# Tokens of the next group turned by VectorE and DRAM, GpSimd's finish in other pieces, and the last out products by head

**Profiler page.** How to read it: one execution, slowest core, us unless ns; L and a number is a source line. 1 busy time by engine, 2 the same in 40 slices (tenths; PEclk the granted TensorE clock), 3 DMA queues, 4 the chain that set the end, 5 groups by cost and what they waited for, 6 DMA issues and landing times.

```text
span 1966.8 us, 34603 instructions
## 1 busy us (share of the span) xinstructions
PE 1947.5 (99%) x10824; PEld 1694.3 (86%) x10824; DVE 1441.6 (73%) x3390; ACT 1283.4 (65%) x2975; POOL 422.4 (21%) x247
## 2 busy tenths in 40 slices
PE   8999999999999999999999999999999999999997
PEld 7888888888888888888888888888888888888886
DVE  6888877777766766766877667676687776677676
ACT  5777756666666666666666666666666666666564
POOL 1111101211531211122251121111235112211113
PEclk9999999999999999999999999999999999999999
DMA  5654364433754344444465543444446444443433
GB/s 188 188 150 147 114 177 126 123 108 110 231 157 123 116 118 120 126 135 123 119 209 153 137 124 101 120 131 123 134 125 208 138 124 137 122 115 114 136 103 97
DMA packets 215247, 267.86 MB, mean 136 GB/s; under 512 B 14529, under 2 KB 177905, under 8 KB 215153
## 3 DMA queue, kind: packets, MB, share of 16 engines
q1 hardware_dynamic: 210992, 253.05, 45.1%
q0 software_dynamic: 4160, 13.63, 2.1%
HBM read 175.01 MB, written 91.62 MB: 136 GB/s over the span
## 4 chain that ended last, share of the span: by engine, by line
PE 96%; DVE 2%; ACT 1%; DMA 1%; issue 0%; SPq 0%; DVEq 0%; POOL 0%; ACTq 0%
PE q_ps L357 12%; PE q_ps L359 12%; PE q_ps L358 12%; PE o_ps L359 6%; PE o_ps L357 6%; PE o_ps L358 6%; PE k_ps L357 6%; PE k_ps L358 6%; PE k_ps L359 6%; PE z_ps L357 4%; PE z_ps L359 4%; PE z_ps L358 3%; PE scores_ps L357 3%; PE scores_ps L359 3%; PE scores_ps L358 3%; PE k_ps L434 1%
## 5 line engine op out<-in xcount | busy, mean ns | idle before, releaser
L659 ACT ACTIVATE probs<-probs,least 128x128 f32<-128x128 f32 (+3 forms) x512 | 282.7, 553 | 236.3 <-DVE least L1118 233.9
L357 PE MATMUL q_ps<-wv_hi,xT_hi 128*128 128x256 f32 x1016 | 297.6, 293 | 0.0
L359 PE MATMUL q_ps<-wv_hi,xT_lo 128*128 128x256 f32 x1016 | 287.5, 283 | 0.0
L358 PE MATMUL q_ps<-wv_lo,xT_hi 128*128 128x256 f32 x1016 | 287.3, 283 | 0.0
L740 POOL TENSOR_TENSOR wo_lo<-raw_qk,wo_hi 128x1024 fp32r<-128x1024 f32 x32 | 76.8, 2400 | 933.6 <-ACT wo_hi L581 907.3
L740 POOL TENSOR_TENSOR wqk_lo<-raw_qk,wqk_hi 128x1024 fp32r<-128x1024 f32 x64 | 161.9, 2530 | 498.9 <-ACT wqk_hi L573 489.8
L1077 DVE TENSOR_TENSOR pT_lo<-turned,pT_hi 128x512 fp32r<-128x512 f32 x254 | 190.1, 781 | 79.7 <-ACT pT_hi L641 79.6
L675 ACT ACTIVATE probs<-probs,rowinv 128x128 f32<-128x128 f32 (+3 forms) x512 | 245.0, 555 | 0.5 <-DVE rowinv L1128 0.5
L1097 DVE STREAM_TRANSPOSE turned<-probs 128x128 f32<-128x128 f32 x762 | 235.5, 369 | 0.0
L1118 DVE CUSTOM_DVE_ANT_0 probs<-scores_ps,mask 128x128 f32<-128x128 f32 (+3 forms) x512 | 224.0, 486 | 6.7 <-issue 0.2
L357 PE MATMUL q_ps<-xT_hi,wqk_hi 128*128 128x512 f32 x512 | 206.6, 404 | 0.4 <-DVE v_lo L908 0.2
(11 more groups left out here) (154 smaller groups left out, 4493.0 us busy)
## 6 DMA issues: line engine op xcount, KB each, us to landing
turned_rows<-turned SPq DMA_DIRECT2D x127, 640.0 KB, 2.9
turned<-turned_rows SPq DMA_DIRECT2D x508, 160.0 KB, 3.3
raw_qk<-in_L_attn_W_Q_dram SPq DMA_DIRECT2D x64, 256.0 KB, 3.9
raw_qk<-in_L_attn_W_K_dram SPq DMA_DIRECT2D x64, 256.0 KB, 4.4
raw_v<-in_L_attn_W_V_dram SPq DMA_DIRECT2D x32, 512.0 KB, 5.2
raw_qk<-in_L_attn_W_O_dram SPq DMA_DIRECT2D x32, 512.0 KB, 5.0
xn<-in_L_attn_x_dram SPq DMA_DIRECT2D x9, 1024.0 KB, 9.2
gate<-in_L_attn_x_dram SPq DMA_DIRECT2D x6, 1024.0 KB, 8.2
```

What stands on the lines that cost most here:

```text
L357: nc.tensor.matmul(ps, left_hi, right_hi, start=first, stop=False, skip_group_check=True)
L358: nc.tensor.matmul(ps, left_hi, right_lo, start=False, stop=False, skip_group_check=True)
L359: return nc.tensor.matmul(ps, left_lo, right_hi, start=False, stop=last, skip_group_check=True)
L659: e = nc.scalar.activation(probs[:, cols], probs[:, cols], ACT.Exp, bias=least[:, i:i + 1], scale=-1.0, accum_out=rowsum[:, i:i + 1])
```

**Starting point.**

| what | value |
|---|---|
| median of 3 runs | 1972.76 us (1968.98 to 1974.34) |
| the profiled execution | 1968.62 us, its span 1966.8 us |
| TensorE (PE) busy | 1947.5 us, 99% |
| VectorE (DVE) busy | 1441.6 us, 73% |
| ScalarE (ACT) busy | 1283.4 us, 65% |
| GpSimd (POOL) busy | 422.4 us, 21% |
| chain that ended last | PE 96%, DVE 2%, ACT 1%, DMA 1% |
| DMA | 267.86 MB, mean 136 GB/s |

**Task.**

```python
xn = _layernorm(x, axis=-1)                      # x: 8 batches, 512 tokens, 512 wide; float32
q = jnp.einsum('bpd,hde->bphe', xn, W_Q) + b_Q   # 16 heads of 128; k and v likewise
scores = jnp.einsum('bqhe,bkhe->bhqk', q, k) / ATTN_SCALE
attn = jax.nn.softmax(jnp.where(causal, scores, IGNORE), axis=-1)
z = jnp.einsum('bkhe,bhqk->bqhe', v, attn)
s = jnp.einsum('bqhe,hed->bqd', z, W_O) + b_O
g = _silu(_L0_ffn_ref(xn, ffn_weight, ffn_bias)) # fp8 quantise and dequantise, product, bias
out = x + s * g
```

**Modification.** In `stage_of` pairs of groups 0 to 2 VectorE normalises the next group's tokens two tiles at a time (`stage_x`), turns their blocks of 32 into `xres`, and SyncE stores that to DRAM and loads it back turned into `xn` (`turn_x`); in the last pair of a group ScalarE and VectorE split straight from there, and TensorE has no `front` in it. The pairs with a stage are written out instead of looped. The loads of the group after that wait for the last remainder (`xT_lo_done`). GpSimd finishes two tiles in the last pair of a group, and four, one and one in the next pair. In the last pair of all, unit 2 makes its out products by head: head 0 of both tiles, then head 1.

```diff
     ffn_rows = ffn_w.rearrange("(t p) d -> p t d", p=P)
+    x_staged_rows = nc.dram_tensor("x_staged_rows", [P, 2 * D], F32).ap()
     turned_rows = nc.dram_tensor("turned_rows", [P, QB * PT_BLOCKS * B], F32).ap()
...
         last_o_ps = [*o_ps, q_ps, k_ps]
+        x_staging = xres[:].rearrange("p s d -> p (s d)").rearrange("p (q t k c) -> p q t k c", q=QB, t=2, k=KT)
+        def staged_x(b, t):
+            half = xn[:, b * TT + t // 2 * 2:b * TT + t // 2 * 2 + 2, :].rearrange("p s d -> p (s d)")
+            return half.rearrange("p (a t k c) -> p t a k c", a=QB, t=2, k=KT)[:, t % 2]
         z_blocks = z_ps[:].rearrange("p (i a c) -> p a i c", a=QB, c=B)
...
         first_loaded = [sem(f"first_loaded{t}") for t in range(TT)]
+        x_staged, x_stored, x_back = sem("x_staged"), sem("x_stored"), sem("x_back")
         stats_loaded = [sem(f"stats_loaded{slot}") for slot in range(2)]
...
                 pair(n, early=True)
-            with eng.Fori(FFN_PAIR + 1, HP - 1) as n:
-                pair(n, twice=True)
+            for n in range(FFN_PAIR + 1, HP - 1):
+                pair(n, twice=True, stage=stage_of(n))
             for group in range(GROUPS - 1):
...
                 pair(start + 1)
-                with eng.Fori(start + 2, start + HP - 1) as n:
-                    pair(n)
+                if group == GROUPS - 2:
+                    with eng.Fori(start + 2, start + HP - 1) as n:
+                        pair(n)
+                else:
+                    pair(start + 2)
+                    for n in range(start + 3, start + HP - 1):
+                        pair(n, stage=stage_of(n))
             pair(PAIRS - 1, last=True)
...
             return (n >> 3) * GT
+        def stage_of(n):
+            m = n % HP
+            if n < HP:
+                halves = {4: {3: 0}, 5: {3: 1}, 6: {1: 2, 3: 3}}
+            else:
+                halves = {3: {3: 0}, 4: {3: 1}, 5: {3: 2}, 6: {3: 3}}
+            return (n // HP + 1, halves[m]) if m in halves else None
+        def staged_half(stage, k, place, twice):
+            if stage is None or place != "before k" or k not in stage[1]:
+                return None
+            return stage[0], stage[1][k] // 2, stage[1][k] % 2
...
-            def pair(n, early=False, next_group=None, last=False):
+            def turn_x(group, b, half):
+                count = (group - 1) * 4 + b * 2 + half
+                sp.wait_ge(x_staged, count + 1)
+                sp.wait_ge(x_back, 16 * QB * count)
+                sp.dma_start(x_staged_rows, xres[:].rearrange("p s d -> p (s d)")).then_inc(x_stored, 16)
+                sp.wait_ge(x_stored, 16 * count + 16)
+                for q in range(QB):
+                    rows = x_staged_rows.rearrange("(a k) (b c) -> k a b c", a=QB, b=QB)[:, :, q, :]
+                    tiles = xn[q * B:(q + 1) * B, b * TT + 2 * half:b * TT + 2 * half + 2, :]
+                    sp.dma_start(tiles.rearrange("p s d -> p (s d)"), rows).then_inc(x_back, 16)
+            def pair(n, early=False, next_group=None, last=False, stage=None):
                 coming = [held(sp, head(n + 1, h)) for h in range(2)]
...
                         turn(n, k)
+                    if stage is not None and k in stage[1]:
+                        turn_x(stage[0], stage[1][k] // 2, stage[1][k] % 2)
                     if early and n == 1 and k == 3:
...
                     if next_group is not None and k == 3:
-                        sp.wait_ge(x_turned, next_group * GT + GT)
+                        sp.wait_ge(xT_lo_done, next_group * GT + GT)
                         for b in range(GB):
...
-            def project_out(b, t, count):
-                if not (isinstance(count, int) and count <= 2):
+            def project_out(b, t, count, heads=(0, 1)):
+                if 0 in heads and not (isinstance(count, int) and count <= 2):
                     pe.wait_ge(acc_done, count - 2)
-                for h in range(2):
+                for h in heads:
                     rows = slice(t * P, (t + 1) * P)
...
                                    wo_hi[:, h, :], wo_lo[:, h, :], h == 0, h == 1)
-                last.then_inc(o_made, 1)
+                if 1 in heads:
+                    last.then_inc(o_made, 1)
...
                             pe.wait_ge(wqk_lo_done, n * 2 + 3)
+                            if next_group is not None:
+                                pe.wait_ge(xT_lo_done, next_group * GT + TT)
                         if k == 0:
...
                             pe.wait_ge(wo_lo_done, n + 1)
-                            if next_group is not None:
-                                pe.wait_ge(xT_lo_done, next_group * GT + TT)
                         count = n * 8 + (k - 2) * 2
-                        z_unit = u - 1 if h == 0 else u - 2
+                        z_unit = u - 1 if h == 0 and not (last and k == 2) else u - 2
                         pe.wait_ge(z_lo_done, z_unit + 1)
...
                             pe.wait_ge(xT_lo_done, group_count(n) + GT)
+                        if last and k == 2:
+                            for i in range(2):
+                                project_out(0, i, count + 1 + i, heads=(0,))
+                            pe.wait_ge(z_lo_done, u)
+                            for i in range(2):
+                                project_out(0, i, count + 1 + i, heads=(1,))
+                            return
                         for i in range(2):
...
                         weigh_v(u - 1, pb, ph, owner * 4 + 2 * pb + 2)
-                    if next_group is not None and h == 1:
-                        base = next_group * GT + b * TT
-                        pe.wait_ge(acc_done, n * 8 + 2 * k - 2)
-                        for t in range(2):
-                            front(b, t, base + t + 1)
                     if not (last and k >= 2):
...
                         if k == 2 and next_group is not None:
-                            pe.wait_ge(xT_lo_done, next_group * GT + TT)
+                            pe.wait_ge(xT_lo_done, next_group * GT + 2)
                         pe.wait_ge(qk_lo_done, u * 2 + 3)
                         project_v(1 if k < 2 else 0, h)
-                    if next_group is not None and h == 1:
-                        for t in range(2, TT):
-                            front(b, t, base + t + 1)
                     if h == 0 and not (first and k == 0):
...
                                      ACT.Copy).then_inc(xT_hi_done, 1)
+            def split_staged_x(group, b, tiles):
+                if b == 0:
+                    act.wait_ge(qk_made, group * (HP * 8) - 4)
+                act.wait_ge(quant_step, (group * HP - 1) * 6 + b)
+                act.wait_ge(x_back, (group - 1) * (16 * QB * 4) + (b + 1) * (16 * QB * 2))
+                for t in tiles:
+                    tokens = xT_hi[:, :, b * SEQ + t * P:b * SEQ + (t + 1) * P].rearrange("p k (a c) -> p a k c", a=QB)
+                    nc.scalar.activation(tokens, staged_x(b, t), ACT.Copy).then_inc(xT_hi_done, 1)
...
                         split_wqk(1, n + 1)
+                    if next_group is not None and k == 1:
+                        split_staged_x(next_group, 0, (2, 3, 0, 1))
                     if more:
                         split_qk(1, u + 1, next_head)
-                    front = next_group is not None and h == 1
                     if not begin:
...
                         split_z(u - 1, head(owner, ph), pb, ph)
-                    if front:
-                        act.wait_ge(quant_step, n * 6 + b)
-                        for t in range(2):
-                            split_x(b, t, next_group * GT + b * TT + t + 1)
+                    if next_group is not None and k == 3:
+                        split_staged_x(next_group, 1, (2, 3, 0, 1))
                     if early and n == FFN_PAIR - 1 and k == 3:
                         square_roots(3, slice(GT, TILES))
-                    late = twice
+                    late = twice or next_group is not None
                     if k == 2 and not last and not late:
...
                         split_wqk(0, n + 1)
-                    if front:
-                        for t in range(2, TT):
-                            split_x(b, t, next_group * GT + b * TT + t + 1)
                     if k == 1 and not last:
...
+                pool.wait_ge(x_stored, (group + 1) * (16 * 4))
                 for tile in tiles:
...
                     pool.wait_ge(ffn_quant, 1)
+                if group is not None and not last:
+                    pool.wait_ge(xT_lo_done, (group + 1) * GT + TT)
                 if done_group is not None:
-                    finish(done_group, range(TT, TT + 2))
+                    pool.wait_ge(xT_lo_done, (done_group + 2) * GT)
+                    finish(done_group, range(2, TT + 2))
                 rest_wo(n)
...
                     rest_wqk(1, n + 1)
-                if group is not None and not last:
```

(79 more changed lines are left out.)

**Estimate beforehand.** TensorE was taken to set the pace, busy for all 60.00 us of the stretch with the third group change. The sum 10.0 + 1.2 - 1.0 = 10.2 us saved gave 1962.5 us, range 1956 to 1974.

**Outcome.** The edit hardly moved the run time (+0.31%).

The changed kernel takes 1977.43 us (median of 22 runs, 1972.44 to 1980.6) against 1969.77 us of the kernel before (median of 22 runs, 1966.77 to 1981.65). The ratio is 1.0031 with a 95% interval of 1.0023 to 1.0039: it is slower, by some 6 us by the ratio, 7.7 us by the medians. The profiled execution took 1979.48 us, its span is 1977.7 us, 10.9 us more than the span before.

The account below looks back on a forecast made before the run.

Parts of the forecast that it names:

- The saving on TensorE: At the three group changes TensorE no longer turns tokens: 12 pieces at 0.83 us, 10.0 us saved, all on the path.
- The stages: In unit 3 of a pair (unit 1 once), VectorE's token work costs some 3.3 us per stage and barely fits.
- The last pair: The out product waited 1.70 us for the fresh z; products of head 0 fill most of it, winning 1.2 us.
- the sum's term for waits: A few short waits around the stages, which lie ahead of k's remainder: 1.0 us in sum, taken off the gain.
- the strongest way to the other side: At group changes, late loads and GpSimd's pieces delay turned probabilities; stages delay k's remainder: 1980 us, chance of slower 0.12.

**Why the prediction was wrong.**

**The main cause.** The changed kernel is slower since GpSimd's remainders of the output and value weights (`wo_lo`, `wv_lo`) fell onto the moment when VectorE makes the remainders of the turned probabilities (`pT_lo`), in unit 2 of each new group. That VectorE work took 4.92, 3.47 and 5.24 us instead of 1.45, TensorE waited 4.05, 3.43 and 2.93 us (10.4 in sum), and then worked at a lower clock, which cost another 5.6 us in sum by the lengths of these units. With GpSimd doing those remainders after two of its tiles in that pair instead of four, only its order altered, the kernel took 1964.49 us instead of 1977.43, 0.38% less than the kernel before, and the waits and the low clock were gone. A smaller part of the waits, up to 1.9 of the 10.4 us by an estimate from the starts, is that the probabilities themselves came late at the first two changes.

**What GpSimd's new order did.** GpSimd works in order, and before, too, it finished tiles 2 to 5 of the old group ahead of `wo_lo` and `wv_lo`. The new waits start this row of four tiles later (at the first change 512.5 us instead of 507.9, as it now waits for the last token remainders), and its first read of x rows, a wait of 5.5 us, ran beside the 2 MB of x loads issued at 511.9. The row ended at 542.8 us instead of 535.9, though ScalarE's hi part for `wo_lo` was ready at 537.7. With only the x loads moved to the second pair of the new group that first wait was 1.2 us and the kernel took 1967.38 us; at the third change, where the remainders still collided while the probabilities were in time, TensorE waited 2.15 us.

**The lock between the two engines.** The Trainium skill, "SBUF — State Buffer", section "🔬 SBUF: two separate sides", says that a VectorE operation with two SBUF inputs and a GpSimd operation that reads SBUF exclude each other for a whole instruction. The rows agree in the main: of the 127 pairs of `pT_lo` operations in the changed kernel, which read two SBUF tiles, 117 overlap GpSimd's work by at most 0.25 us and took 1.39 to 1.46 us. Of the ten that overlap it more, nine took longer, up to 5.24 us, and one did not (1.45 us at an overlap of 0.5 us). One single operation took up to 4.51 us after the change and at most 2.25 us before.

**The saving on TensorE** was forecast as 10.0 us, by the starts of the pieces in which it had turned the tokens. It was 10.5 us (two units in each of the three changes fell by 1.75 us each). Right.

**The stages**, in which VectorE normalises and turns two tiles of the next tokens, were forecast to cost it some 3.3 us each and to fit in its free time with 1 us of waits in sum. One took 3.0 us (1299.0 to 1302.1), and no wait of TensorE of 0.1 us or more lies in a unit with one. Right, and even a little pessimistic.

**The last pair** was forecast to give 1.2 us, since the out products of head 0 would fill a wait of 1.70 us. That wait fell to 0.25 us and the unit did get shorter by 1.4 us, but the chain through the probabilities took 1.1 us of it back in the next unit (wait for `pT_lo` 2.19 us instead of 1.19), so that 0.3 us were left. The term was mis-sized: the next weighing waits for probabilities whose chain starts at the scores of the unit before, and from those scores to the weighing it is 19.49 us instead of 19.79, however early the out products are done.

**The step that failed** is the sum's term for waits. It put all waits of TensorE at 1.0 us, those of the stages, and had none for the group changes themselves, where the order of GpSimd's and ScalarE's work had changed; measured there were 10.4 + 5.4 us of waits and 5.6 us of lost clock. The text named the late x loads and GpSimd's pieces of four as the strongest way to the other side, and gave a slower kernel 12%; it put the harm in the turned probabilities' transfers and in the stages. (Its prices, 2 us in 3 changes and 1 us in 12 stages, add to 18 us, which is already more than the gain of 11.2 us and gives 1980 us, not just the gain gone.) The harm came by that pair of changes, but mostly through VectorE and GpSimd getting in each other's way. Besides, the sum priced a wait at its own length, while here 10.4 us of waits cost another 5.6 us in clock. And a second row of waits, 5.4 us for the q and k weight remainders of head 1 (`wqk_lo`) in unit 0 of a new group, was not foreseen: ScalarE's split of the head 0 weights had been put behind v in the last pair of a group, and with it GpSimd's remainders there came late. Moving it back alone removed these waits and gained nothing (1977.31 us), since the wait for `pT_lo` stayed at 3.4 us. With all three places mended (GpSimd's order, the x loads, ScalarE's split) the kernel took 1959.86 us, 0.65% less than the kernel before.

**What to carry to other kernels.**

When work leaves the busiest engine, look at when the slackest engine will run its two-input operations after the change, and lay them over the critical remainders of VectorE: a busy share of 21% for GpSimd says nothing about it. In an engine that works in order, put short pieces with a near deadline ahead of long rows of loads and stores. And where the rows around a wait show the clock falling, count it as more than its length: in this case 10.4 us of waits of 3 to 4 us each made the units 16.0 us longer.

**What the runs showed of the hardware.**

With the x loads moved, a wait of 2.15 us left the granted clock at 1.00 in its 20 us; in the changed kernel waits of 2.93, 3.43 and 4.05 us were followed by stretches at 0.91, 0.91 and 0.83 of 20 us each. The first 20 us of the program had a granted clock of 1.00 in the profiles of the kernels before and after, 0.91 or 0.83 in those of the four experiments. At the scores near 400 us the experiments' traces are 0.7 to 3.0 us behind the one before (the two at 0.83 by 2.3 and 3.0 us), so differences of that size between two profiled spans can come from the start and not from the edit.
